# Which engines issue the stores and moves at the end of the mixer stage

### What does this kernel compute?

```python
# --- layer 0 (metaformer) ---
x = x + _L0_conv_ref(_ln_c(x), ...)        # ends with two spectral convolutions M0, M1, norms, a residual
t = _to_tokens(x)
t = t + _L0_ffn_ref(_ln_t(t), L0_ffn_sigma, L0_ffn_phi, ...)

def _stu_conv(phi, u, n):
    sgn = jnp.where(jnp.arange(sl) % 2 == 0, 1.0, -1.0).astype(u.dtype)
    Vf = jnp.fft.rfft(phi, n=n, axis=0)
    Uf_p = jnp.fft.rfft(u, n=n, axis=1)
    Uf_m = jnp.fft.rfft(u * sgn[None, :, None], n=n, axis=1)
    ...
def _compute_spectral(u, sigma, phi, Mpp, Mpm):
    U_plus, U_minus = _stu_conv(phi, u, PADDED_SL)
    s = sigma ** SIGMA_POW
    out = jnp.einsum('btkd,k,kde->bte', U_plus, s, Mpp)
    out = out + jnp.einsum('btkd,k,kde->bte', U_minus, s, Mpm)
    return out
```

### What was edited?

GpSimd issues no transfer any more. SyncE issues the token moves of all four quarters, then for quarters 0 to 2 the stores and all eight first-group moves (quarter 2: moves first, then stores). ScalarE issues the last quarter's eight moves, prepares the first filter tiles, and then issues the last quarter's four stores. One semaphore counts all first-group moves instead of two, and VectorE waits for two quarters' stores at the start of the next stage instead of one.

```diff
         def move_tokens(eng, j, i):
-            eng.dma_start(blocks[j][...].rearrange("b (t d) -> b t d", d=HW), un[j][:, i, :])\
-               .then_inc(ub_loaded[j], 16)
-
-        def move_firsts(eng, j, half):
-            for i, c in enumerate(ORDER if j == PARTS - 1 else range(4)):
-                eng.wait_ge(x_copied, 4 * j + (i + 1 if j == PARTS - 1 else 4))
-                move_first(eng, j, 2 * c + half)
+            return eng.dma_start(blocks[j][...].rearrange("b (t d) -> b t d", d=HW), un[j][:, i, :])
+
+        def store_spectra(eng, j):
+            for r in range(4):
+                eng.dma_start(sub(a["xt_d"], (PARTS * r + j) * SPECTRUM, [[4 * PARTS * SPECTRUM, NQ // 2], [1, SPECTRUM]]),
+                              xt[j][NQ // 2 * r:NQ // 2 * r + NQ // 2, :]).then_inc(stu.spectra_stored[j], 16)
...
         @block.sync
...
-                    move_tokens(sp, j, i)
-            for j in range(PARTS):
-                move_firsts(sp, j, 0)
+                    move_tokens(sp, j, i).then_inc(ub_loaded[j], 16)
+            for i in range(OWN):
+                sp.wait_ge(u_normed, i + 1)
+                move_tokens(sp, PARTS - 1, i).then_inc(ub_loaded[PARTS - 1], 16)
+            for j in range(PARTS - 1):
+                sp.wait_ge(x_copied, 4 * j + 4)
+                if j < 2:
+                    store_spectra(sp, j)
+                for r in range(HB):
+                    move_first(sp, j, r).then_inc(stu.x_first_loaded, 16)
+            store_spectra(sp, 2)
...
         @block.gpsimd
...
-            for i in range(OWN):
-                p.wait_ge(u_normed, i + 1)
-                move_tokens(p, PARTS - 1, i)
-            for j in range(PARTS):
-                if j == PARTS - 1:
-                    move_firsts(p, j, 1)
-                p.wait_ge(x_copied, 4 * j + 4)
-                for r in range(4):
-                    p.dma_start(sub(a["xt_d"], ...), xt[j][...]).then_inc(stu.spectra_stored[j], 16)
-                if j < PARTS - 1:
-                    move_firsts(p, j, 1)
...
         @block.scalar
...
+            s_.wait_ge(x_copied, 4 * PARTS)
+            for r in range(HB):
+                move_first(s_, PARTS - 1, r).then_inc(stu.x_first_loaded, 16)
             for n in range(PREPARED):
                 stu.tile_high(s_, n).then_inc(first_tiles_high, 1)
+            store_spectra(s_, PARTS - 1)
...
 # stage_stu_filter: SyncE and ScalarE
-            for loaded in stu.x_first_loaded:
-                sp.wait_ge(loaded, 16 * HB * SEGS // 2)
+            sp.wait_ge(stu.x_first_loaded, 16 * HB * SEGS)
...
 # stage_stu_filter: VectorE
-            v.wait_ge(stu.spectra_stored[0], 64)
+            for j in range(2):
+                v.wait_ge(stu.spectra_stored[j], 64)
```

More of the change, by code:

```diff
@@ L1508, in move_tokens @@
         def move_tokens(eng, j, i):
-            eng.dma_start(blocks[j][2 * OWN * i:2 * OWN * i + 2 * OWN, :].rearrange("b (t d) -> b t d", d=HW), un[j][:, i, :])\
-               .then_inc(ub_loaded[j], 16)
-        def move_firsts(eng, j, half):
-            for i, c in enumerate(ORDER if j == PARTS - 1 else range(4)):
-                eng.wait_ge(x_copied, 4 * j + (i + 1 if j == PARTS - 1 else 4))
-                move_first(eng, j, 2 * c + half)
+            return eng.dma_start(blocks[j][2 * OWN * i:2 * OWN * i + 2 * OWN, :].rearrange("b (t d) -> b t d", d=HW), un[j][:, i, :])
+        def store_spectra(eng, j):
+            for r in range(4):
+                eng.dma_start(sub(a["xt_d"], (PARTS * r + j) * SPECTRUM, [[4 * PARTS * SPECTRUM, NQ // 2], [1, SPECTRUM]]),
+                              xt[j][NQ // 2 * r:NQ // 2 * r + NQ // 2, :]).then_inc(stu.spectra_stored[j], 16)
         def move_first(eng, j, p):
-            eng.dma_start(stu.x_first[bass.ds(HB * j + p, 4, 4 * HB), 0:QP, :, :].rearrange("p q s d -> p q (s d)"),
-                          xt[j][bass.ds(0, 4 * QP, NGROUPS), ROW * p:ROW * p + ROW]).then_inc(stu.x_first_loaded[p % 2], 16)
+            return eng.dma_start(stu.x_first[bass.ds(HB * j + p, 4, 4 * HB), 0:QP, :, :].rearrange("p q s d -> p q (s d)"),
+                          xt[j][bass.ds(0, 4 * QP, NGROUPS), ROW * p:ROW * p + ROW])
         @block.sync
@@ L1737, in _ @@
                      .then_inc(g_kept, 1)
-            for i in range(OWN):
-                p.wait_ge(u_normed, i + 1)
-                move_tokens(p, PARTS - 1, i)
-            for j in range(PARTS):
-                if j == PARTS - 1:
-                    move_firsts(p, j, 1)
-                p.wait_ge(x_copied, 4 * j + 4)
-                for r in range(4):
-                    p.dma_start(sub(a["xt_d"], (PARTS * r + j) * SPECTRUM, [[4 * PARTS * SPECTRUM, NQ // 2], [1, SPECTRUM]]),
-                                xt[j][NQ // 2 * r:NQ // 2 * r + NQ // 2, :]).then_inc(stu.spectra_stored[j], 16)
-                if j < PARTS - 1:
-                    move_firsts(p, j, 1)
         @block.scalar
@@ L1962, in sems @@
     def sems(self, nc):
-        self.x_first_loaded = [nc.alloc_semaphore(f"stu_x_first_loaded_by_{n}") for n in ("sp", "pool")]
+        self.x_first_loaded = nc.alloc_semaphore("stu_x_first_loaded")
         self.spectra_stored = [nc.alloc_semaphore(f"stu_spectra{j}_stored") for j in range(SEGS)]
@@ L2515, in _ @@
         def _(act):
-            for loaded in stu.x_first_loaded:
-                act.wait_ge(loaded, 16 * HB * SEGS // 2)
+            act.wait_ge(stu.x_first_loaded, 16 * HB * SEGS)
             for q in range(QP):
```

### What does the profiler show before the change?

One profiled execution on the slowest core, in us unless ns is written; L12 is line 12 of the kernel. 1 busy time (PEld: TensorE's weight loads), 2 busy tenths in 40 slices (PEclk: granted clock), 3 DMA queues, 4 the chain that ended last, 5 costly groups with the idle time before them and its releaser, 6 DMA issues. The chain is left out here.

```text
span 624.0 us, 11314 instructions; the slowest of 8 cores (614.9 to 624.0 us)
## 1 busy us (share of the span) xinstructions
PE 446.7 (72%) x4138; PEld 341.9 (55%) x4138; DVE 443.2 (71%) x1078; ACT 306.6 (49%) x584; POOL 210.1 (34%) x384
## 2 busy tenths in 40 slices
PE   0489374699819489697413519999999998399676
PEld 0356141222205276475212417999999997399663
DVE  3978889799925568879796316888888882756177
ACT  1245221543327578555137616777777761355045
POOL 0278446698634351464255920000001010000005
PEclk9999659599968699989655958999999999599958
DMA  5599439914596500020003842334343603300001
GB/s 135 188 260 291 149 73 199 204 49 111 120 171 168 136 8 2 19 59 1 1 23 91 235 134 84 102 104 110 102 102 68 116 4 45 93 1 9 27 2 34
DMA packets 78258, 59.75 MB, mean 96 GB/s; under 512 B 26825, under 2 KB 72905, under 8 KB 76794
## 3 DMA queue, kind: packets, MB, share of 16 engines
q1 hardware_dynamic: 74510, 50.04, 32.3%
q0 software_dynamic: 2112, 7.08, 4.1%
q10 hardware_dynamic: 1580, 1.90, 1.6%
HBM read 41.75 MB, written 12.11 MB: 86 GB/s over the span
## 5 line engine op out<-in xcount | busy, mean ns | idle before, releaser
L2555 DVE TENSOR_TENSOR s_w_low<-s_banks,s_w_high 128x1024 fp32r<-128x1024 f32 x64 | 78.4, 1224 | 28.2 <-ACT s_w_high L2528 28.2
L2528 ACT ACTIVATE s_w_high<-s_banks 128x1024 fp32r<-128x1024 f32 x64 | 65.8, 1028 | 35.0 <-PE s_banks L2592 35.0
L2307 POOL MEMSET s_x_low<- 128x1792 f32 (+1 forms) x2 | 3.3, 1672 | 149.2 <-PE s_banks L2592 149.2
L2592 PE MATMUL s_banks<-stu_t_high,s_x_high 64*128 64x256 f32 x256 | 37.2, 287 | 19.4 <-DVE s_x_low L2546 19.4
L2608 PE MATMUL s_banks<-s_w_high,stu_me_high 64*128 64x256 f32 x256 | 37.0, 286 | 0.6 <-DVE s_w_low L2555 0.6
L2608 PE MATMUL s_banks<-s_w_high,stu_mo_high 64*128 64x256 f32 x256 | 36.9, 285 | 0.6 <-DVE s_w_low L2555 0.6
L2592 PE MATMUL s_banks<-stu_t_high,s_x_low 64*128 64x256 f32 x256 | 36.6, 283 | 0.0
L2592 PE MATMUL s_banks<-stu_t_low,s_x_high 64*128 64x256 f32 x256 | 36.4, 282 | 0.0
L2592 PEld LDWEIGHTS s_banks<-stu_t_high,s_x_high 64*128 64x128 f32 x256 | 24.6, 189 | 21.5 <-DVE s_x_low L2546 19.8
L2608 PE MATMUL s_banks<-s_w_high,stu_me_low 64*128 64x256 f32 x256 | 36.2, 279 | 0.0
L2608 PE MATMUL s_banks<-s_w_low,stu_mo_high 64*128 64x256 f32 x256 | 36.0, 278 | 0.0
(11 more groups left out here) (503 smaller groups left out, 1513.7 us busy)
## 6 DMA issues: line engine op xcount, KB each, us to landing
stu_t_low<-g_d SPq DMA_DIRECT2D x64, 144.0 KB, 2.7
s_x_low<-xt_d SPq DMA_DIRECT2D x7, 512.0 KB, 4.3
stu_room<-in_M_phi_plus SPq DMA_DIRECT2D x6, 512.0 KB, 10.0
stu_room<-in_M_phi_minus SPq DMA_DIRECT2D x6, 512.0 KB, 8.9
acts<-in_x SPq DMA_DIRECT2D x4, 512.0 KB, 9.5
xn_d<-acts SPq DMA_DIRECT2D x8, 256.0 KB, 4.2
g_d<-big SPq DMA_DIRECT2D x4, 512.0 KB, 5.3
big<-xf_d SPq DMA_DIRECT2D x8, 256.0 KB, 5.4
```

Of the source, the lines that this page charges most:

```text
L2307: p.memset(self.bands[n][1].bitcast(F32), 0.0).then_inc(self.zeroed, 1)
L2528: act.activation(spread(w[0], n, q), product(n * QP + q), ACT.Copy).then_inc(w_high, 1)
L2555: v.tensor_tensor(spread(w[1], n, q), product(n * QP + q), spread(w[0], n, q).bitcast(F32), ALU.subtract)\
L2592: mm = pe.matmul(psw[:, m % SLOTS, half, WIDTH * to:WIDTH * to + WIDTH], xs[xh][rows, g % XRING, q, s, :], tf[th][rows, m % (HIGH_RING, RI ...
```

### What were the times without the change?

| | before |
|---|---|
| time, median of 3 runs | 624.97 us |
| the profiled execution's time | 625.82 us |
| its span on the slowest core (core 1) | 624.0 us |
| TensorE busy | 446.7 us, 72% |
| VectorE busy | 443.2 us, 71% |
| ScalarE busy | 306.6 us, 49% |
| GpSimd busy | 210.1 us, 34% |
| hardware queue q1 / software queue q0 | 50.04 MB / 7.08 MB |

### What happened to the run time?

The kernel now needs 1.0% more time.

The changed kernel takes 632.94 us against 626.88 us (medians of 12 runs each); the ratio is 1.0101, with a 95% interval of 1.0081 to 1.0121, so it is about 6.3 us slower, that is by 1.0%. Two of the changed kernel's executions, at 660.5 and 663.0 us, were disturbed (the cores of one die showed a lower granted clock); the ratios leave such executions out. The profiled execution of the changed kernel has a span of 630.6 us on its slowest core, core 2.

What follows compares the result with a forecast made beforehand. The prediction took issuing and traffic of stores and moves to bound the mixer's tail; SyncE's later end cost what GpSimd's empty queue gave back, 1 or 2 us, a sum close to zero: 625 us, between 619 and 639 us.

Steps and rivals of the forecast that it cites:

- What bounds the tail: Mixer's tail: issuing and traffic of stores and moves set the next stage's start; near the transfers' limit for part only.
- SyncE free near 345.5 us: Mixer's tail: SyncE takes eight more token moves, about 5 us, and is free near 345.5 us.
- SyncE's 36 issues in 20 us: SyncE behind the tokens: 12 stores and 24 moves take 6 + 14 = 20 us, last issue ending near 365.5 us.
- The traffic hardly ends before the old 366 or 367 us: Transfers in the tail: the bytes are the same, so traffic hardly ends before 366 or 367 us.
- ScalarE hidden: ScalarE's tail: eight moves and four stores, 4.6 + 1.5 + 2 us behind 354, end near 362 us and stay hidden.
- GpSimd's empty queue gives back 1 or 2 us: Barrier at the tail's end: GpSimd's queue has nothing left to finish, which may give back 1 or 2 us.
- The slower side: SyncE's moves cost 1.46 us, issues take 41 us: 645 us, half the penalty 635 us; slower by over 1%: chance 0.35.
- The result: Whole kernel: 625 us, between 619 and 639 us, with a chance of 0.53 for within 1%.

### Why was the prediction right in its range and wrong in its sum?

The main cause of the slowdown: SyncE became the only engine behind whose last issue the stage ends, and its 36 stores and moves took 28.3 us in one line, so that the gap without computation grew from 16.1 to 21.9 us. Before, GpSimd's 32 issues (17.4 us of issuing) and SyncE's 16 (16.0 us) ran side by side; in one line the cost of issuing and the hold-ups by traffic add up. With the stores' bytes nearly taken away the gap was 14.0 us and with 12 of SyncE's small moves left out 14.5 us, and either made the kernel as fast as before (ratios 1.0002 and 0.9995). With four store issues moved to GpSimd, bytes kept, nothing changed (21.9 us).

- What bounds the tail. The prediction said that issuing and traffic set the next stage's start, and that stands. It also said that traffic was the limit for only a part of the gap. In the kernel before the transfers' share was 0.82 over 21.9 us and still 0.69 in the last 5 of them, and the next stage followed 3.7 us behind the software queue's last packet on every core, as GpSimd's last step in the block, a DRAIN of 11 us, ended only 2.0 us behind that packet. So the landing of GpSimd's transfers was the limit nearly to the end.
- SyncE free near 345.5 us. This step held: it put SyncE's last token move 8.4 us ahead of the last spectrum copy, and the median of the cores is 8.0 us.
- SyncE's 36 issues in 20 us, at 0.5 us a store and 0.57 us a move. This is the step that failed. The prices were GpSimd's; on SyncE the rows of one core gave 0.75 us a store (9.1 us for 12) and 0.79 us a move (19.0 us for 24), 28 us in all. (GpSimd gave up 40 issues, not the 36 that the prediction counts; SyncE's own count of 36 behind the tokens is right.) With the stores' bytes nearly gone the same 36 issues took 20.3 us, so the 20 us were right for a queue with hardly any traffic. What was left out was the 8 us of hold-ups by the transfers ahead. The row of SyncE's moves in the kernel before, 1.46 us each, had warned of it.
- The traffic hardly ends before the old 366 or 367 us. It ended much later, at about 379 us on the core shown. The same 4.8 to 4.9 MB took 31.6 us instead of 21.9, as the transfer engines stood at a share of 0.12 while moves were issued. It mattered less, since the barrier did not wait for the hardware queue: the next stage had begun at 378.46 us with its last packets still to come.
- ScalarE hidden. Right, though its issues ended 11.6 us behind the last copy (367.8 against 356.2 us), not 8.
- GpSimd's empty queue gives back 1 or 2 us. The mechanism was right, the size too small, and no row stood behind it: from the last issue of any engine to the next stage it took 7.7 us before and 1.8 us after, so 5.9 us came back. Without that the gap would have grown by nearly 12 us.
- The slower side. It said that SyncE's moves would cost their 1.46 us, for 645 us, or half of that penalty for 635 us. That is the mechanism that came, at two fifths of its strength: the 36 issues exceeded the 20 us by 8.3 us, not by 21.
- The result. Named as likeliest were 625 us and no change; it is 1.0% slower, at 632.94 us, inside 619 to 639 us. That was in part luck: the issues took 8 us more than the sum had, the barrier gave back some 4 us more than it had, and the two errors partly cancelled.

Open: the rest of the program, from the next stage's start on, has a median of 251.1 us before and 252.5 us after in one execution each, and 251.2 us with SyncE's stores and moves in turns. No run isolates that difference. The first load of stored spectra in the next stage was issued 1.5 to 1.7 us behind its start in the changed kernel, whose last stores were then still in flight, and 0.1 us in the other two, but the cores of one execution of the kernel before already scatter from 250.7 to 253.7 us. Open is also why a transfer ahead holds up the issue of the next: the runs show that it does, not where it waits.

### What carries over to other kernels?

Count the issues of each queue and their hold-ups before moving them together: a queue that issues both large stores and many small moves pays the sum of the two (28.3 us here), where two queues side by side pay nearer the longer one (17.4 and 16.0 us of issuing). Take the price of an issue from rows of the same engine under the same traffic, not from another engine's rows. And compare what the new queue costs with what the old one held back at the barrier: here 5.9 us came back, and still the change lost.

### What did the runs show of the hardware?

- Joining four stores of 256 KB in one of 1 MB with an outermost dimension of 4 kept the transfers' share at 0.25 and raised the changed kernel's time from 632.94 to 651.82 us, though the one issue cost SyncE only 0.53 to 0.77 us.
- A move of 16 KB takes SyncE 0.53 us to issue with hardly any traffic, 0.79 us on average among stores of 256 KB, and 1.6 to 1.7 us behind a store of 1 MB that ran at a share of 0.25. The issue of a transfer is not independent of the transfers before it, even of those that another engine issued: eight moves took 8.1 us with GpSimd's 1 MB in flight and 5.7 us without (medians of the cores).
- At the end of the block GpSimd's last step, a DRAIN, ended 2.0 us behind the software queue's last packet on every core of the kernel before, and the next stage began 1.7 us behind it. SyncE's last step took 0.1 us with its own transfers in flight, and the next stage began 1.8 us behind its last issue, before they had landed.
